# Split queries and keys of the second attention turned by DMA in place of TensorE

**Profiler page.** How to read it: one execution, slowest core, us unless ns; L and a number is a source line. 1 busy time by engine, 2 the same in 40 slices (tenths; PEclk the granted TensorE clock), 3 DMA queues, 4 the chain that set the end, 5 groups by cost and what they waited for, 6 DMA issues and landing times.

```text
span 397.0 us, 9308 instructions
## 1 busy us (share of the span) xinstructions
PE 366.7 (92%) x3768; PEld 305.9 (77%) x3768; DVE 234.5 (59%) x611; ACT 197.6 (50%) x403; POOL 91.7 (23%) x173
## 2 busy tenths in 40 slices
PE   1777899999999999999998999999899999997896
PEld 1466888888988888878886877878778787785783
DVE  6689668889997247302399013873756556427134
ACT  1666337567656424232343133656745665666452
POOL 7882113241123223202540312410004000200000
PEclk9988559999999999999999989999989999999899
DMA  9991000000000000000000000000000000000000
GB/s 188 415 390 72 2 1 2 0 3 2 2 0 2 2 0 2 2 3 1 2 2 2 1 3 0 2 2 0 4 28 2 0 2 30 2 1 3 25 0 27
DMA packets 8218, 12.16 MB, mean 31 GB/s; under 512 B 4464, under 2 KB 6768, under 8 KB 7408
## 3 DMA queue, kind: packets, MB, share of 16 engines
q1 hardware_dynamic: 8176, 11.57, 8.7%
HBM read 10.52 MB, written 1.05 MB: 29 GB/s over the span
## 4 chain that ended last, share of the span: by engine, by line
PE 85%; DVE 9%; issue 3%; ACT 2%; POOL 1%; DVEq 0%; POOLq 0%
PE Y L1252 26%; PE H L1252 24%; PE S L1252 20%; PE S L1293 4%; PE S L1353 3%; PE S L1260 2%; PE S L1317 2%; PE S L1269 1%; PE S L1418 1%; DVE PT L1016 1%; DVE MN L1015 1%; PE S L1326 1%; DVE K L1229 0%; DVE KQS L1075 0%; ACT YS L821 0%
## 5 line engine op out<-in xcount | busy, mean ns | idle before, releaser
L1252 PE MATMUL H<-XT,WF 128*128 128x256 f32 x256 | 64.3, 399 | 0.0
L1252 PE MATMUL Y<-WP,A 128*128 128x256 f32 x256 | 59.7, 381 | 0.0
L895 POOL TENSOR_TENSOR A<-R 128x512 f32<-128x512 f32 x32 | 33.4, 1043 | 98.5 <-ACT R L775 96.6
L1252 PEld LDWEIGHTS H<-XT,WF 128*128 128x128 f32 x256 | 49.0, 199 | 8.1 <-ACT R L775 0.8
L1252 PEld LDWEIGHTS Y<-WP,A 128*128 128x128 f32 x256 | 47.5, 190 | 6.0 <-issue 0.2
L803 ACT ACTIVATE A<-H,B 128x256 f32<-128x256 f32 x84 | 35.5, 473 | 28.5 <-PE H L1252 27.0
L775 ACT ACTIVATE R<-H 128x512 f32<-128x512 f32 x32 | 19.1, 597 | 58.5 <-PE H L1252 52.4
L1252 PE MATMUL Y<-A,W 128*128 128x256 f32 x168 | 45.9, 386 | 0.8 <-DVE YG L1206 0.8
L1252 PE MATMUL H<-GH,W 128*128 128x256 f32 x168 | 45.1, 396 | 0.4 <-ACT GH L792 0.4
L1206 DVE TENSOR_TENSOR YG<-YS,Y 128x256 f32<-128x256 f32 x32 | 13.5, 420 | 39.6 <-ACT YS L821 39.2
L1252 PEld LDWEIGHTS H<-GH,W 128*128 128x128 f32 x168 | 31.6, 197 | 6.1 <-issue 1.3
(11 more groups left out here) (189 smaller groups left out, 659.9 us busy)
## 6 DMA issues: line engine op xcount, KB each, us to landing
W<-in_w SPq DMA_DIRECT2D x2, 1344.0 KB, 11.4
WF<-in_wf SPq DMA_DIRECT2D x2, 1024.0 KB, 7.5
WP<-in_wp SPq DMA_DIRECT2D x2, 1024.0 KB, 9.6
X<-in_x SPq DMA_DIRECT2D x8, 128.0 KB, 8.2
out_dram<-X SPq DMA_DIRECT2D x8, 128.0 KB, 1.7
CD<-in_ctx_in SPq DMA_DIRECT2D x2, 256.0 KB, 5.3
C<-in_ctx_in SPq DMA_DIRECT2D x1, 256.0 KB, 3.0
CT<-in_ctxT SPq DMA_DIRECT2D x1, 256.0 KB, 4.0
```

The lines of the kernel that those rows point to most:

```text
L895: nc.gpsimd.tensor_tensor(flat(A0[:, n % 2, :, :]), R0[:, n % 2, :], R0[:, n % 2, :], ALU.mult).then_inc(a0_ready, 1)
L1252: return nc.tensor.matmul(o, a, b, start=start, stop=stop, skip_group_check=shared)
```

**Old kernel.**

| what | before |
|---|---|
| time, median of 3 runs (lowest to highest) | 395.7 us (394.09 to 398.71) |
| the profiled execution's own time (its span) | 397.0 us |
| TensorE matmuls busy | 366.7 us, 92% |
| VectorE busy | 234.5 us, 59% |
| ScalarE busy | 197.6 us, 50% |
| GpSimd busy | 91.7 us, 23% |
| TensorE's share of the chain that ended last | 85% |
| matmuls busy in the 20 us from 60, 80, 100, 120 us | 20.00 us in each, granted clock 1.00 |
| matmuls busy in the 20 us from 160, 180, 200, 220 us | 19.16, 20.00, 17.91, 19.08 us |
| matmuls busy in the 20 us from 320, 340, 360 us | 18.99, 19.78, 16.34 us |
| L1353, transposes of split queries and keys | 256 on TensorE, between 31.8 and 315.5 us |
| L1083, VectorE copies of turned keys | 16, median 676 ns |

**Task.**

```python
x = x + attention_0(layernorm(x), ctx, ctx)      # 32 query heads of 8, 8 key heads
x = x + ffn_0(layernorm(x), ...)                 # 2 experts of 256 -> 1024 -> 256, best one taken
x = x + attention_1(layernorm(x), ctx, Wq, Wkv)  # below
x = x + ffn_1(layernorm(x), ...)                 # 8 experts of 128 to 512 hidden, best two, and a shared one

def attention_1(q, latent_kv, Wq, Wkv_expand):
    qp = q @ Wq.T
    kv = latent_kv @ Wkv_expand.T
    k, v = jnp.split(kv, 2, axis=-1)             # then 16 heads of 16 each
    scores = jnp.einsum('bhqd,bhkd->bhqk', qh, kh) * inv_sqrt_d
    scores = jnp.where(causal, scores, jnp.finfo(scores.dtype).min)
    attn = jax.nn.softmax(scores, axis=-1)
    out = jnp.einsum('bhqk,bhkd->bhqd', attn, vh)
    return out.transpose(0, 2, 1, 3).reshape(b, sq, H) @ Wout.T
```

**Patch.** Both kinds of turning in the second attention leave TensorE. SyncE issues, for each of the eight tiles, one DMA transpose of the whole of KQS (128 x 2048 bf16, 512 KB) into KT1 when the keys are split, and one into QT1 when the queries are. For that KQS has eight slots per head instead of six, of which the last two are set to zero once, and KT1 and QT1 have 128 rows instead of 96, so the scores' products now run over 128 rows. The steps "k" and "q" no longer claim PSUM banks, and the copies out of PSUM are gone. SyncE now takes these steps and the stores of the results from the scheduler too ("st"). The scheduler's weights (URGENCY, SWITCH, CHANGE, SLACK) have other values, so the order of the work on all engines is another; its rule that holds back a feed-forward's first step is now a dependency. GX and GH, buffers of the second feed-forward, lie in the space of CD, a context buffer of the first attention, to make room. In the diff the weight tables and the lists of handlers are left out.

```diff
@@ -53,7 +53,7 @@
 
 
 BANKS = {"S": 4, "H": 2, "Y": 2}
-FILLS = {(part, s): "S" for part, names in (("attn0", "q k s p o n"), ("attn1", "kv k q s p o x w m n a r"),
+FILLS = {(part, s): "S" for part, names in (("attn0", "q k s p o n"), ("attn1", "kv s p o x w m n a r"),
                                             ("ffn0", "x r"), ("ffn1", "x r g d z")) for s in names.split()}
 FILLS |= {("ffn0", "u"): "H", ("ffn0", "y"): "Y", ("ffn1", "c"): "H", ("ffn1", "y"): "Y", ("ffn1", "o"): "Y"}
 def ring_of(s):
...
@@ -72,43 +72,47 @@
...
-                  x="pe .23 act .37", w="pe .87 dve 2.34", q="pe .47 act 1.01", s="pe .6 dve .69",
...
+                  x="pe .23 act .37", w="pe .87 dve 2.34", q="sp .5", s="pe .6 dve .69",
...
-                 w="pe .43", y="act .47 dve .88", o="pe 1.3 dve .42", b="act .22", z="pe 1.12 dve .16")}
+                 w="pe .43", y="act .47 dve .88", o="pe 1.3 dve .42", st="sp .5", b="act .22", z="pe 1.12 dve .16")}
...
-LOADED = {("attn0", "c"): 4.6, ("attn0", "b"): 12.0, ("ffn0", "u"): 23.0, ("attn1", "kv"): 9.0, ("ffn1", "z"): 33.0,
+LOADED = {("attn1", "k"): 21.0, ("attn0", "c"): 4.6, ("attn0", "b"): 12.0, ("ffn0", "u"): 23.0, ("attn1", "kv"): 9.0, ("ffn1", "z"): 33.0,
           ("ffn1", "b"): 38.0, ("ffn1", "c"): 38.0, ("attn1", "w"): 33.0}
 LOADED_X = [3.4, 5.0, 12.5, 13.0, 26.0, 26.5, 27.0, 27.5]
-LATENCY = {"pe": 0.24, "act": 0.08, "dve": 0.07, "pool": 0.08}
+LATENCY = {"pe": 0.24, "act": 0.08, "dve": 0.07, "pool": 0.08, "sp": 0.1}
+LAND = {("attn1", "k"): 3.2, ("attn1", "q"): 3.2}
...
-SWITCH = 200.8
-CHANGE = 7.3
-SLACK = {"pe": 0.02, "act": 0.02, "dve": 0.43, "pool": 0.08}
+SWITCH = 4397.5
+CHANGE = 98.8
+SLACK = {"act": 0.2, "dve": 0.356, "pe": 0.001, "pool": 2.535, "sp": 0.192}
...
@@ -190,12 +194,12 @@
         add(a("ln"), a("v"))
         add(a("x"), a("ln"))
         for i in range(2):
-            add(a("k", i), a("kv"))
-            add(a("q", i), a("w"))
-            add(a("s", i), a("k", 1), a("q", i))
+            add(a("s", i), a("k"), a("q"))
             add(a("p", i), a("m"))
             add(a("o", i), a("p", 1))
-        add(a("w"), a("x"), a("k", 1))
+        add(a("k"), a("kv"))
+        add(a("w"), a("x"), a("k"))
+        add(a("q"), a("w"))
         add(a("m"), a("s", 1))
         add(a("n"), a("o", 1))
         add(a("a"), a("n"))
@@ -203,8 +207,9 @@
         if t == 0:
             need(a("s"), ("const", 0, "m", 0))
         if t >= 2:
-            for later, first in (("kv", "r"), ("v", "ln"), ("ln", "r")):
-                need(a(later), a(first, t=t - 2))
+            for later, first in (("kv", ("r", 0)), ("v", ("ln", 0)), ("ln", ("r", 0)), ("k", ("p", 1)),
+                                 ("q", ("n", 0))):
+                need(a(later), a(*first, t=t - 2))
 
     def ffn0(g):
         def f(name, i=0, g=g):
@@ -240,6 +245,7 @@
         add(f("g"), f("t"))
         add(f("d"), f("x"))
         need(f("d"), f("r"), of=0)
+        need(f("d"), ("attn0", TILES - 1, "b", 0), part=1)
         for i, (e, c) in enumerate(WORK):
             if i % 2 == 0:
                 add(f("c", i // 2), f("d"))
...
@@ -275,13 +282,12 @@
         ffn1(g)
     first, last = {"ffn0": ("u", 0), "ffn1": ("c", 0)}, {"ffn0": ("d", BLOCKS0 - 1), "ffn1": ("o", 1)}
     for a, b in zip(BODIES, BODIES[1:]):
+        need(b + ("v", 0), a + ("x", 0), of=0)
         need(b + first[b[0]], a + last[a[0]], of=0)
     return steps, needs
 
 
 def make_orders():
-
-
     steps, needs = steps_and_needs()
     known, follow = set(steps), {}
     for p, firsts in needs.items():
@@ -298,26 +304,28 @@
             later = s[:3] + (s[3] + 1,)
             if later in known and k < len(work_of(later)):
                 ways.append(way_to_end(later, k))
-            way[s, k] = work[k][1] + LATENCY[work[k][0]] + max(ways, default=0.0)
+            land = LAND.get((s[0], s[2]), 0.0) if k == 0 else 0.0
+            way[s, k] = work[k][1] + land + LATENCY[work[k][0]] + max(ways, default=0.0)
         return way[s, k]
 
     def urgency(s, k):
-        g = s[1] if s[0][0] == "f" else s[1] // 2
         base, step = URGENCY[s[0]][s[2]]
-        return way_to_end(s, k) + base - step * g
-
+        return way_to_end(s, k) + base - step * s[1] / len_of[s[0], s[2]]
+
+    len_of = {}
+    for s in steps:
+        len_of[s[0], s[2]] = max(len_of.get((s[0], s[2]), 1), s[1] + 1)
     queues = {}
     for s in sorted(steps, key=lambda s: (s[1], s[3]), reverse=True):
         for k, (e, _) in enumerate(work_of(s)):
             queues.setdefault((e, s[0], s[2], k), []).append(s)
-    orders = {e: [] for e in ("pe", "act", "dve", "pool")}
+    orders = {e: [] for e in ("pe", "act", "dve", "pool", "sp")}
     free = dict.fromkeys(orders, 0.0)
     done, read = {}, {}
     used = {b: [] for b in BANKS}
-    tiled, table, head = False, None, None
+    tiled, table = False, None
 
     def ready(s, k):
-
         e = work_of(s)[k][0]
         at = LOADED_X[s[1]] if (s[0], s[2], k) == ("attn0", "v", 0) else LOADED.get((s[0], s[2]), 0.0)
         firsts = [(s, k - 1)] * (k > 0) + needs.get((s, k), [])
...
@@ -461,14 +464,14 @@
         XA = sb("XA", [P, 2, D], fp32)
         XAT = sb("XAT", [P, 2, DC, P], fp32)
         R1 = sb("R1", [P, 2, D], fp32)
-        KQS = sb("KQS", [P, 2, NH1, SLOTS, HD1], bf16)
+        KQS = sb("KQS", [P, 2, NH1, 8, HD1], bf16)
         V1 = sb("V1", [P, 2, NH1, 32], fp32)
         QT1_OT1 = sb("QT1_OT1", [P, 2, NH1, P], bf16)
-        KT1 = sb("KT1", [SLOTS * HD1, 2, NH1, P], bf16)
+        KT1 = sb("KT1", [P, 2, NH1, P], bf16)
         MS1 = sb("MS1", [P, 2, P], bf16)
         MT1 = sb("MT1", [P, 2, P], bf16)
         PT1 = sb("PT1", [P, 2, NH1, S], fp32)
-        QT1 = QT1_OT1[0:SLOTS * HD1, :, :, :]
+        QT1 = QT1_OT1
         OT1 = QT1_OT1[:, :, 0:8, :].bitcast(fp32).rearrange("p t (a b) s -> p t a b s", b=2)
         O1 = XA
         O1T = R1[:, :, :].rearrange("p t (c r) -> p t c r", r=P)
@@ -500,8 +503,9 @@
         GR = sb("GR", [P, 2, E1], fp32)
         GS = sb("GS", [P, 2, P], bf16)
         GTT = sb("GTT", [P, GT], bf16)
-        GX = sb("GX", [P, DC, GT], fp32)
-        GH = sb("GH", [P, GT], fp32)
+        GXH = CD[:, :, :].rearrange("p b d -> p (b d)")
+        GX = GXH[:, 0:DC * GT].rearrange("p (c r) -> p c r", r=GT)
+        GH = GXH[:, DC * GT:(DC + 1) * GT]
 
         A1, YS, YG = A0[:, :, :, :].rearrange("p a b s -> p (a b) s"), sb("YS", [P, 2, GT], fp32), sb("YG", [P, 2, GT], fp32)
         ACC = sb("ACC", [P, GT], fp32)
@@ -581,6 +585,8 @@
             else:
                 filled(eng, "ffn1", g, "y", EXPERTS.index(e))
 
+        ld_kt1 = [sem(f"ld_kt1{j}") for j in range(2)]
+        ld_qt1 = [sem(f"ld_qt1{j}") for j in range(2)]
         ld_x = [sem(f"ld_x{t}") for t in range(TILES)]
         ld_c = sem("ld_c")
         ld_cd = sem("ld_cd")
@@ -682,10 +688,31 @@
                 sp.dma_start(dst, src).then_inc(ld_small, 16)
             sp.dma_start(W2[:, :, :], w2).then_inc(ld_w2, 16)
             sp.dma_start(W1[:, :, :], w1).then_inc(ld_w1, 16)
-            for t in range(TILES):
-
-                read_out(sp, "ffn1", t // 2, "o", t % 2)
+
+            def turn_keys1(t, _):
+
+                sp.wait_ge(ks1_ready, t + 1)
+                if t >= 2:
+
+                    filled(sp, "attn1", t - 2, "p", 1)
+                sp.dma_start(KT1[:, t % 2, :, :], flat(KQS[:, t % 2, :, :, :]), transpose=True).then_inc(ld_kt1[t % 2], 16)
+
+            def turn_queries1(t, _):
+
+                sp.wait_ge(qs1_ready, t + 1)
+                if t >= 2:
+
+                    filled(sp, "attn1", t - 2, "n", 0)
+                sp.dma_start(QT1[:, t % 2, :, :], flat(KQS[:, t % 2, :, :, :]), transpose=True).then_inc(ld_qt1[t % 2], 16)
+
+            def store(g, k):
+
+                t = 2 * g + k
+                read_out(sp, "ffn1", g, "o", k)
                 sp.dma_start(out[t * P:(t + 1) * P, :], X[:, t, :]).then_inc(stored, 16)
+
+            run("sp", {("attn1", "k"): turn_keys1,
+                       ("attn1", "q"): turn_queries1, ("ffn1", "st"): store})
             sp.wait_ge(stored, 16 * TILES)
 
 
@@ -706,7 +733,6 @@
             h |= evacuate("attn0", "p", lambda t, i: flat(PT[:, t % 2, 4 * i:4 * i + 4, :]), lambda b, i: b[:, :])
             h |= evacuate("attn0", "o", lambda t, i: flat(OT[:, t % 2, :, :]), lambda b, i: b[:, :])
             h |= evacuate("attn1", "x", lambda t, i: flat(XAT[:, t % 2, :, :]), lambda b, i: b[:, 0:D])
-            h |= evacuate("attn1", "q", lambda t, i: QT1[:, t % 2, 8 * i:8 * i + 8, :], lambda b, i: heads(b, 96, 8))
             h |= evacuate("attn1", "m", lambda t, i: MT1[:, t % 2, :], lambda b, i: b[:, :].bitcast(bf16)[:, 0:P])
             h |= evacuate("attn1", "o", lambda t, i: OT1[:, t % 2, :, i, :],
                           lambda b, i: b[:, 0:256].rearrange("p (h s) -> p h s", s=S))
@@ -1068,20 +1094,15 @@
             def queries1(t, _):
                 b, done = filled(dve, "attn1", t, "w", 0)
 
```

(45 more changed lines are left out.)

**Effect.** The edit saved 2.9% of the run time.

The kernel with the change takes 383.73 us (median of 4 runs, 382.5 to 386.62) against 395.53 us for the kernel before in the same comparison: a ratio of 0.9711, with a 95% interval of 0.9652 to 0.9771, or 11.8 us less. The profiled execution has a span of 382.7 us, 14.3 us under the 397.0 us of before.

The account below looks back on a forecast made before the run. The prediction took TensorE to bound the kernel: 395.7 us less 17.0 us of transposes plus 3 us given back for latency and the new order made 381.7 us, predicted as 382 us, between 374 and 392.

Parts of the forecast that it names:

- TensorE bounds the kernel: Where the change acts: TensorE busy 92% of the span, holding 85% of the chain that ended last.
- 256 transposes of 0.067 us are worth 17.0 us: Second attention: all transposes of split queries and keys leave a full TensorE, saving 17.0 us.
- The transfers take 4 to 8 us: The 16 added transfers of 512 KB: 4 to 8 us each, estimated from plain loads.
- fit under feed-forward blocks that stand there anyway: Between query transposes and scores, 5.5 us apart in the first tile: latency fits under work like its 3.51 us feed-forward block.
- The keys are turned long ahead: Second attention: the keys need only the context, so they are turned long ahead; no cost counted.
- Three us are given back near 200 us: Where VectorE's splits hold the chain: 3 us lost to the longer way from queries to scores and the new order.
- The new weights of the scheduler as a side matter in the 3 us: Whole kernel: the new order of work counted only as part of the 3 us given back.
- My sum: Whole kernel: 395.7 - 17.0 + 3 = 381.7 us.
- My strongest way to the other side: 16 transfers of say 15 us hold one queue 240 us, some 30 us uncovered: near 410 us; slower by over 1%: 0.12.

**Why the prediction was right, and where it was not.**

**The main cause.** The change takes 17 us off a full TensorE, and the new order of work hides the latency of what comes in its place. Both are needed. With the DMA transposes put into the old order (every engine's list of steps as in the kernel before) the kernel took 396.4 us, a ratio of 1.0012 to the kernel before. With 256 extra transposes on TensorE in the new order it took 399.15 us, 15.6 us more than the changed kernel by the difference of the ratios. The two together take 383.73 us, against 395.53 us before. That it is the latency which the order hides is shown by leaving the query transfers out of both: it saved 12.3 us in the old order and nothing in the new.

**TensorE bounds the kernel, and 256 transposes of 0.067 us are worth 17.0 us: right.** Matmul time fell by 16.8 us, and putting as many transposes back cost 0.061 us each. The ground was stated too strongly: of the eleven stretches of 20 us that I had listed five, not most, showed TensorE busy throughout, and only four had a clock beside them.

**The transfers take 4 to 8 us and fit under feed-forward blocks that stand there anyway: right for the changed kernel, wrong as a reason.** They land after 4.2 us, and leaving the query transfers out of the changed kernel moved its time from 383.73 to 384.78 us, which is within the noise. But I had read the room for them from the first tile of the old order and took it for all eight. In the old order the same omission gained 12.3 us by the difference of the ratios (1.0012 and 0.97): there other tiles' scores stand close behind the split of the queries, and TensorE waited on the landing of query transfers for 8.9 us in three places. Behind each of them the granted clock was lower (0.80, 0.74 and 0.66), and matmul time was 357.6 us with the query transfers and 349.6 us without, so in the profiled executions more than half of that cost was slower matmuls and not idle time. The Trainium skill's page "Advanced Engine Details and Errata", section "X-Bar Transpose (TRN2)", has transposes "as fast as regular DMAs". The traces agree roughly: 512 KB land in 4.2 us, where plain loads of 256 KB took 3.2 to 12.4 us and of 1024 KB 7.6 and 9.7 us in the crowded start; no run moves the same bytes both ways. The speed of the transfer was not what decided.

**The keys are turned long ahead: wrong for the later tiles, at no cost.** Before, VectorE began its last copy of turned keys at 306.1 us and its last split of queries at 308.7, 2.6 us later. In the old order with the transfers it waited 4.5 us for two key transfers, yet leaving these out too gained nothing (ratios 0.97 and 0.9704).

**Three us are given back near 200 us, where VectorE's splits hold the chain, and in the new order: too little, and the place was wrong.** With 17.0 us off and 11.8 us gained, 5.2 us were given back. Between 180 and 220 us TensorE was busy for all of the 40 us. The profiled kernel is 18.4 us ahead when ScalarE copies the last group's turned rows, and 4.1 us of that are lost in the tail. There the new order turns the gates before the GELU of the narrowed rows, whose table load of 1.28 us then starts at 350.61 us, behind them; the hand-over takes 12.67 us in place of 10.15, and 10 us at a granted clock of 0.50 to 0.59 follow. With that pair of steps swapped back, the kernel took 379.29 us, 4.4 us less by the difference of the ratios, and its first hidden product started 9.6 us after the copy. So this hand-over and the low clock behind it account for most of the 5.2 us, though the intervals of the two ratios overlap and the size is rough. The page "ScalarE: Activation LUTs" of the Trainium skill, section "What ACT_TABLE_LOAD costs", gives about 1283 ns for the load, and the 1.28 us of the trace agree.

**The new weights of the scheduler as a side matter in the 3 us: the largest miss.** My sum would have given the same 382 us to the old order with the transfers, which took 396.4 us. The total came out right because the change brought both parts, and that was luck as far as the order goes: it was named only as a small loss, and it was worth 12 us. My strongest way to the other side, a slow transfer, missed it as well: a transfer as quick as I had supposed already leaves nothing of the gain if the order does not make room.

**What stays open.** Without query transfers the old order takes 0.970 of the time before, which is 12 us less and not 17. In the profiled executions matmul time fell by 17.1 us (366.7 to 349.6), and TensorE's idle time rose by 4.6 us (30.3 to 34.9), so the missing part stands there as idle time; which waits it consists of was not tested. The granted clock of the first 60 us was also lower than before (0.67 and 0.52 in the two stretches of 20 us from 20 us, against 0.83 and 0.57), which would be 20 x (0.16 + 0.05) = 4.2 us by the clock lost, an estimate that no run tests. Against it as the reason speaks an execution at a mean granted clock of 0.969 that took 382.75 us, where the kernel before took 394.94 and 395.78 us at 0.970. In the old order one of the query transfers was also issued 0.2 us after the split, behind a key transfer, and landed after 5.0 us in place of 4.2; that share of the 12.3 us was not separated. Nor was it shown that the waits lower the clock: it stands lower behind all three, but without the query transfers TensorE was busy for only 2.57 us from 205 to 210 us, and the clock there was 1.00.

**What to carry to other kernels.**

Moving work from the full engine to DMA pays only in an order that puts other work between the producer and the consumer of the transfer; when an order is fixed in advance, as here, change it together with the operation, and judge neither alone. To find out which half earned a gain, strike the old steps out of the old order and run that, and remove the transfer in both orders: the same 4.2 us cost about 12 us in one and nothing that showed in the other. After a new order, read the hand-overs where no other work is left, since one pair of steps in the last of them was worth about 4 us here.

**What the runs showed of the hardware.**

- A DMA transpose of 128 x 2048 bf16 between two places in SBUF held SyncE for 1.7 to 1.9 us in most cases and landed 4.2 us after its issue; at the start, among the weight loads, one held SyncE for 10.9 us and the slowest landing took 12.9 us. SyncE issued nothing else in that time.
- The 16 transfers brought the packets from 8218 to 41496, 2080 for each 512 KB, so about 250 bytes apiece; the mean DMA share of the 20 us from 280 us was 0.68, with no plain load and only two plain stores of 128 KB under way.
- A pause of TensorE cost more than its length here: the swap of two steps shortened it by 3.1 us and the kernel by about 4.4 us, with a granted clock of 0.85 in place of 0.50 behind it. With the query transfers in the old order the same 3512 matmuls took 8.0 us longer than without, with a clock of 0.66 to 0.80 behind the three waits.
